# Operands of each product 64 bytes out of step, and another entry into the experts

### What is the reference?

```python
x = x + tanh(g_xattn[0]) * attention_16_heads(layernorm(x), ctx)          # Wq, Wk, Wv, Wo, 16 heads of 64
# 32 experts, width 128, top 8 of softmax(x @ gate_w.T), weights renormalised
n = layernorm(x)
for e in range(32):
    g, u = split(n @ gate_up_w[e].T)
    acc += (u * silu(g)) @ down_w[e].T * comb[:, e]
x = x + tanh(g_ffn[0]) * acc
# one head of 256, with biases
q, k, v = layernorm(x) @ Wq.T + bq, ctx @ Wk.T + bk, ctx @ Wv.T + bv
x = x + tanh(g_xattn[1]) * softmax(q @ k.T / 16) @ v
# 4 dense experts of width 512, top 2 of 4; router on layer_norm(h, rn_g, rn_b), h = layernorm(x)
hid = relu(layer_norm(h @ w1[e], ln_g[e], ln_b[e]))
out = layer_norm(sum over the top 2 of (hid @ w2[e]) * weight, on_g, on_b)
x = x + tanh(g_ffn[1]) * out
```

### Which lines change?

Spacer tiles of 64 bytes per partition (`half_line`) are put between tiles, so that activations of a product start at even and weights at odd multiples of 64 bytes within a partition. `CV` leaves the ring for bank `sc[1]`, and the dense router's logits (`L`) for `py[1]`. The product of the second attention's query weights with the keys (`query_keys`) moves from after the experts to before them, and the `Silu` table is loaded ahead of the first expert: the router's exponentials are formed from two `Silu` results and their quotient. Eight filler matmuls (`keep_warm(8)`) stand where the moved product was. The loads of `w1` follow pairs 6, 8, 10 and 12 (before: 6 to 9), those of `w2` follow all pairs (before: 10 to 13).

```diff
 DENSE_FROM = 22
+W1_AFTER = (6, 8, 10, 12)
 E1, H1 = 4, 512
...
 RING_JOBS = ([f"K{i}" for i in range(CH // 2)] + [f"Q{i}" for i in range(CH // 2)] + [f"V{n}" for n in range(4)]
-             + ["CK", "CV", "RS", "LG"]
-             + ["XC0", "XC1", "CP0", "CP1", "XD0", "XD1", "L"]
+             + ["CK", "RS", "LG"]
+             + ["XC0", "XC1", "CP0", "CP1", "XD0", "XD1"]
              + [f"Z{e}{h}" for e in range(E1) for h in range(2)])
...
     with ExitStack() as stack:
+        half_lines = itertools.count()
         def sb(name, shape, dt=F32, where=stack):
...
             return [sb(f"{name}_hi", shape, F32R, where), sb(f"{name}_lo", shape, F32R, where)]
+        def half_line(where=stack):
+            where.enter_context(nc.sbuf_tensor(f"half_line{next(half_lines)}", [P, 16], F32))
...
         aq = sb("aq", [P, KC, D])
+        half_line()
         ak_hi, av_hi = (sb(f"{n}_hi", [P, KC, D], F32R) for n in ("ak", "av"))
...
         ak, av = [ak_hi, ak_lo], [av_hi, av_lo]
+        half_line()
         ckT, cmT = sb("ckT", [P, KC, TOK]), sb("cmT", [P, KC, TOK])
...
         blog, brest, share = (sb(n, [P, TILES, EXPERTS]) for n in ("blog", "brest", "share"))
+        below, above = (sb(n, [P, TILES, EXPERTS]) for n in ("below", "above"))
+        minus_one = sb("minus_one", [P, 1])
         btop = sb("btop", [P, TILES, TOPK])
...
-        sb("pad", [P, 24])
         with ExitStack() as a:
...
             kT, qT = (sb(n, [P, CH, TOK], F32, a) for n in ("kT", "qT"))
+            half_line(a)
             oT_hi = sb("oT_hi", [P, CH, TOK], F32R, a)
...
             sb("under_wk", [P, KC, HD], F32, over_wq)
+            half_line(over_wq)
             oT_lo = sb("oT_lo", [P, CH, TOK], F32R, over_wq)
...
             oacc, xb, oz, out = (sb(n, [P, TILES, D], F32, d) for n in ("oacc", "xb", "oz", "outs"))
+            half_line(d)
+            half_line(d)
             stack.push(d.pop_all())
...
             silu = sb("silu", [P, 2, TOK], F32, b)
+            half_line(b)
             hx = pair("hx", [P, H_SLOTS, TOK], b)
...
             cp, cpT = (sb(n, [P, TILES, P], F32, c) for n in ("cp", "cpT"))
+            half_line(c)
             xdT = pair("xdT", [P, KC, TOK], c)
+            half_line(c)
             w2 = pair("w2", [P, E2S, HC1 * D], c)
+            half_line(c)
             ax = pair("ax", [P, 4, 2, TOK], c)
...
         taken |= {f"V{n}": (vs_done, n + 1) for n in range(4)}
-        taken |= {"CK": (ckm_out, KC), "CV": (cv_out, 1), "RS": (rsum_done, 1), "LG": (blog_done, 1), "L": (dlogits_done, TILES)}
+        taken |= {"CK": (ckm_out, KC), "RS": (rsum_done, 1), "LG": (blog_done, 1)}
         for t in range(TILES):
...
-        CONSTS = 4
+        CONSTS = 5
...
                     sp.wait_ge(o_done, TILES)
-                for name, first, landed in (("w1", RAW_SLOTS + 3, w1_in), ("w2", RAW_SLOTS + 7, w2_in)):
-                    if first <= p < first + E1:
-                        sp.dma_start(wd_raw[name][:, p - first, :], dram[name][p - first, :, :]).then_inc(landed, 16)
+                if p in W1_AFTER:
+                    e = W1_AFTER.index(p)
+                    sp.dma_start(wd_raw["w1"][:, e, :], dram["w1"][e, :, :]).then_inc(w1_in, 16)
+            for e in range(E1):
+                sp.dma_start(wd_raw["w2"][:, e, :], dram["w2"][e, :, :]).then_inc(w2_in, 16)
             for t in range(TILES):
...
             pool.memset(neghalf[:, :], -0.5).then_inc(const_done, 1)
-            pool.wait_ge(const_done, 3)
+            pool.memset(minus_one[:, :], -1.0).then_inc(const_done, 1)
+            pool.wait_ge(const_done, 4)
             pool.affine_select(out=ident[:, :], in_=ident[:, :], compare_op=ALU.not_equal, fill=1.0, base=0,
...
-            x_b_hi(0)
             for c in range(KC):
...
                                ).then_inc(ckm_out, 1)
+            x_b_hi(0)
+            act.wait_ge(const_done, CONSTS)
+            act.activation(warm[:, 0:1], neghalf[:, 0:1], ACT.Silu).then_inc(warm_done, 1)
             weights_hi(5)
             x_b_hi(1)
-            weights_hi(6)
-            act.wait_ge(blog_done, 1)
-            act.activation(bex, blog[:, :, :], ACT.Exp).then_inc(bex_done, 1)
-            act.wait_ge(const_done, CONSTS)
-            act.activation(warm[:, 0:1], neghalf[:, 0:1], ACT.Silu).then_inc(warm_done, 1)
+            act.wait_ge(cm_done, 1)
+            act.activation(cmT[:, :, :], sc[3][:, :].rearrange("p (c n) -> p c n", c=KC), ACT.Copy, scale=D ** -0.5).then_inc(ckm_out, 1)
...
                 act.activation(silu[:, e % 2, :], sc[e % 2][:, 0:TOK], ACT.Silu).then_inc(silu_done, 1)
+                if e == 0:
+                    weights_hi(SPLIT_SLOTS - 2)
+                    act.wait_ge(blog_done, 1)
+                    act.activation(below[:, :, :], blog[:, :, :], ACT.Silu).then_inc(bsilu_done, 1)
+                    act.activation(above[:, :, :], blog[:, :, :], ACT.Silu, scale=minus_one[:, 0:1]).then_inc(bsilu_done, 1)
                 if e == 1:
...
             second_hi(1)
-            act.wait_ge(cm_done, 1)
-            act.activation(cmT[:, :, :], sc[2][:, :].rearrange("p (c n) -> p c n", c=KC), ACT.Copy, scale=D ** -0.5).then_inc(ckm_out, 1)
             for t in range(TILES):
...
             x_b(1)
-            dve.wait_ge(job_done, done_value("CV"))
+            dve.wait_ge(job_done, done_value("RS"))
+            dve.tensor_copy(rsums[:, :, :], bank_of("RS")[:, 0:2 * E1].rearrange("p (n e) -> p n e", n=2)).then_inc(rsum_done, 1)
+            dve.wait_ge(cv_done, 1)
             dve.wait_ge(bv_done, 1)
-            dve.scalar_tensor_tensor(cv[:, :, :], bank_of("CV")[:, :].rearrange("p (t n) -> p t n", t=TILES), tg[:, 1:2],
+            dve.scalar_tensor_tensor(cv[:, :, :], sc[1][:, :].rearrange("p (t n) -> p t n", t=TILES), tg[:, 1:2],
                                      vec["bv"].unsqueeze(1).broadcast_to([P, TILES, D]), ALU.mult, ALU.add).then_inc(cv_out, 1)
             x_b_lo(1)
-            dve.wait_ge(job_done, done_value("RS"))
-            dve.tensor_copy(rsums[:, :, :], bank_of("RS")[:, 0:2 * E1].rearrange("p (n e) -> p n e", n=2)).then_inc(rsum_done, 1)
...
                 step(dve.tensor_reduce(bneg[:, :], logits, AX_X, ALU.max, negate=True))
-                dve.tensor_tensor(blog[:, :, :], logits, over(bneg, EXPERTS), ALU.add).then_inc(blog_done, 1)
+                dve.scalar_tensor_tensor(blog[:, :, :], logits, -1.0, over(bneg, EXPERTS), ALU.add, ALU.add).then_inc(blog_done, 1)
...
             def largest():
-                dve.wait_ge(bex_done, 1)
+                dve.wait_ge(bsilu_done, 2)
+                step(dve.reciprocal(above[:, :, :], above[:, :, :]))
+                step(dve.scalar_tensor_tensor(bex, below[:, :, :], -1.0, above[:, :, :], ALU.mult, ALU.mult))
                 for t in range(TILES):
...
             dve.wait_ge(rshift_done, TILES)
-            dve.wait_ge(job_done, done_value("L"))
-            for t in range(TILES):
-                dve.scalar_tensor_tensor(dlogits[:, t, :], bank_of("L")[:, t * E1:t * E1 + E1], rstd[:, r + t:r + t + 1],
+            dve.wait_ge(logits_done, 1)
+            for t in range(TILES):
+                dve.scalar_tensor_tensor(dlogits[:, t, :], py[1][:, t * E1:t * E1 + E1], rstd[:, r + t:r + t + 1],
                                          rshift[:, t, :], ALU.mult, ALU.add).then_inc(dlogits_done, 1)
...
             outs(1, 1)
-            out = turn("CV")
             pe.wait_ge(c_lo, 2)
-            for t in range(TILES):
-                ins = product(out[:, t * D:t * D + D], lambda p, k: ctx[p][:, k, at_tile(t)], lambda q, k: av[q][:, k, :], KC)
-            ins.then_inc(job_done, 1)
+            pe.wait_ge(exp_done, UNITS)
+            for t in range(TILES):
+                ins = product(sc[1][:, t * D:t * D + D], lambda p, k: ctx[p][:, k, at_tile(t)], lambda q, k: av[q][:, k, :], KC)
+            ins.then_inc(cv_done, 1)
             out = turn("RS")
...
+            def query_keys(c):
+                if c == 0:
+                    pe.wait_ge(aq_in, 16)
+                    pe.wait_ge(ckm_out, KC)
+                ins = product32(sc[3][:, c * TOK:c * TOK + TOK], lambda k: aq[:, k, c * P:c * P + P], lambda k: ckT[:, k, :], KC)
+                if c == KC - 1:
+                    ins.then_inc(cm_done, 1)
             router_logits(0)
+            query_keys(0)
             x_b(1)
+            query_keys(1)
...
                         continue
+                    if e == 1:
+                        pe.wait_ge((cv_out, ckm_out)[half], (1, KC + 1)[half])
                     if e >= 2:
...
-            pe.wait_ge(aq_in, 16)
-            pe.wait_ge(ckm_out, KC)
-            for c in range(KC):
-                ins = product32(sc[2][:, c * TOK:c * TOK + TOK], lambda k: aq[:, k, c * P:c * P + P], lambda k: ckT[:, k, :], KC)
-            ins.then_inc(cm_done, 1)
             pe.wait_ge(bq_done, 1)
...
```

(19 more changed lines are left out.)

### Where does the old version spend its time?

One profiled execution on the slowest core, in us unless ns is written; L12 is line 12 of the kernel. 1 busy time (PEld: TensorE's weight loads), 2 busy tenths in 40 slices (PEclk: granted clock), 3 DMA queues, 4 the chain that ended last, 5 costly groups with the idle time before them and its releaser, 6 DMA issues.

```text
span 170.5 us, 3361 instructions; the slowest of 8 cores (167.1 to 170.5 us)
## 1 busy us (share of the span) xinstructions
PE 156.2 (92%) x1170; PEld 145.3 (85%) x1170; DVE 113.9 (67%) x307; ACT 97.1 (57%) x236; POOL 105.9 (62%) x78
## 2 busy tenths in 40 slices
PE   7899699899959999999999999999899797999980
PEld 7689578689949999999999999999887686898960
DVE  0538686948341687777777776788864787898574
ACT  3057259998523666666666669943577206459400
POOL 2107989962785478888888888899449662121011
PEclk9999999999985899999999999999999999999999
DMA  4999998005053248999999981000000000000001
GB/s 128 287 300 315 305 321 293 7 3 187 0 185 99 89 125 256 284 308 290 332 300 288 344 278 42 4 0 0 0 0 6 0 0 0 4 2 0 0 0 62
DMA packets 6064, 23.20 MB, mean 136 GB/s; under 512 B 800, under 2 KB 1056, under 8 KB 5792
## 3 DMA queue, kind: packets, MB, share of 16 engines
q1 hardware_dynamic: 5904, 22.74, 42.5%
q10 hardware_dynamic: 144, 0.26, 0.5%
HBM read 22.73 MB, written 0.26 MB: 135 GB/s over the span
## 4 chain that ended last, share of the span: by engine, by line
PE 61%; POOL 12%; DVE 12%; issue 6%; ACT 4%; DMA 3%; DVEq 0%; POOLq 0%; ACTq 0%
PE sc L915 29%; PE ring L915 9%; PE py L915 7%; PE ring L909 5%; POOL moe_lo L310 4%; PE py L1188 4%; POOL wo_lo L332 3%; DMA ctxT<-in_ctxT 3%; DVE stats L558 3%; POOL rstd L302 2%; POOL wq_lo L322 2%; ACT z L526 1%; ACT a L538 1%; DVE wo_hi L612 1%; PE py L1202 1%
## 5 line engine op out<-in xcount | busy, mean ns | idle before, releaser
L310 POOL TENSOR_TENSOR moe_lo<-moe_raw,moe_hi 128x768 fp32r<-128x768 f32 x32 | 59.0, 1847 | 12.8 <-ACT moe_hi L370 11.8
L302 POOL TENSOR_TENSOR rstd<-ve,neghalf 128x1 f32<-128x1 f32 (+1 forms) x18 | 11.1, 619 | 41.1 <-DVE ve L563 40.8
L915 PE MATMUL sc<-xbT_hi,moe_hi 128*128 128x256 f32 x126 | 36.5, 289 | 0.0
L915 PE MATMUL sc<-xbT_lo,moe_hi 128*128 128x256 f32 x126 | 36.3, 288 | 0.0
L915 PE MATMUL sc<-xbT_hi,moe_lo 128*128 128x256 f32 x126 | 36.1, 287 | 0.0
L370 ACT ACTIVATE moe_hi<-moe_raw 128x768 fp32r<-128x768 f32 x32 | 27.5, 860 | 14.6 <-PE ring L915 7.4
L915 PEld LDWEIGHTS sc<-xbT_hi,moe_hi 128*128 128x128 f32 x126 | 24.7, 196 | 0.0
L915 PEld LDWEIGHTS sc<-xbT_lo,moe_hi 128*128 128x128 f32 x126 | 24.6, 195 | 0.0
L915 PEld LDWEIGHTS sc<-xbT_hi,moe_lo 128*128 128x128 f32 x126 | 24.6, 195 | 0.0
L742 DVE TENSOR_TENSOR hx_lo<-sc,hx_hi 128x256 fp32r<-128x256 f32 x32 | 13.6, 424 | 13.9 <-ACT hx_hi L480 13.6
L735 DVE TENSOR_TENSOR sc<-silu,sc 128x256 f32<-128x256 f32 x32 | 13.5, 421 | 4.5 <-ACT silu L472 4.1
(11 more groups left out here) (211 smaller groups left out, 425.5 us busy)
## 6 DMA issues: line engine op xcount, KB each, us to landing
moe_raw<-in_moe SPq DMA_DIRECT2D x16, 768.0 KB, 6.6
w_raw<-in_w SPq DMA_DIRECT2D x8, 512.0 KB, 8.1
wk<-in_wk SPq DMA_DIRECT2D x4, 256.0 KB, 5.6
wv<-in_wv SPq DMA_DIRECT2D x1, 1024.0 KB, 10.5
wo<-in_wo SPq DMA_DIRECT2D x1, 1024.0 KB, 13.6
wq<-in_wq SPq DMA_DIRECT2D x2, 256.0 KB, 7.6
wq<-in_wq SPq DMA_DIRECT2D x1, 512.0 KB, 8.6
small<-in_rows SPq DMA_DIRECT2D x1, 384.0 KB, 15.1
```

Of the source, the lines that this page charges most:

```text
L302: pool.tensor_tensor(rstd[:, n:n + k], ve[:, n:n + k], neghalf[:, 0:k], ALU.pow).then_inc(rstd_done, 1)
L310: pool.tensor_tensor(moe[1][:, s, :], moe_raw[:, e // 2 % RAW_SLOTS, e % 2, :], moe[0][:, s, :].bitcast(F32), ALU.subtract).then_inc(wlo_d ...
L915: ins = pe.matmul(out, stationary(p, k), moving(q, k), start=k == 0 and n == 0, stop=k == chunks - 1 and n == 2)
```

### What were the times without the change?

| | |
|---|---|
| time, median of 3 runs | 173.13 us (173.01 to 173.17) |
| profiled execution | 172.26 us, span 170.5 us on the slowest core |
| PE busy | 156.2 us (92%) x1170 |
| DVE / ACT / POOL busy | 113.9 (67%) / 97.1 (57%) / 105.9 us (62%) |
| expert weights, low part (POOL) | x32, mean 1847 ns |
| expert weights, high part (ACT) | x32, mean 860 ns |
| granted clock of TensorE, 20 to 45 / 45 to 54 / 54 to 58 / 58 to 70 us | 1.00 / 0.79 / 0.62 / 1.00 |
| share of the chain that ended last | PE 61%, POOL 12%, DVE 12%, issue 6%, ACT 4%, DMA 3% |

### What did the forecast say?

TensorE was taken to set the pace in the experts. Gains of 5.8 (layout), 0.2 (entry), 2.8 (clock), 0.3 (exit) and 0.6 (other products) sum to 9.7 us, giving 163.4 us, range 160.3 to 169.8.

### Did it help?

Change in run time: -2.4%.

The changed kernel takes 168.69 us (median; 168.2 to 170.9), before 173.12 us in the same comparison, or 4.4 us less; the ratio of the two is 0.976, 95% interval 0.973 to 0.979. The forecast was 163.4 us with a range of 160.3 to 169.8. In many executions of the experiments the cores of one die or of both had a granted clock of 0.81 to 0.87 over the whole kernel; they are left out throughout, and at 0.81 the experts took 79.1 us from the first gate to the last down product with all operands even as with the changed layout, so what is said of layouts holds for the full clock.

What follows compares the result with a forecast made beforehand.

Steps and rivals of the forecast that it cites:

- 10 ns a product for the layout: Experts' products on TensorE: unequal parity of the two operands saves 10 of 118.9 ns, 5.8 us for 576 products.
- no fall of the clock at the entry, 2.8 us: Entry into the experts: TensorE stays busy, the granted clock doesn't fall, and 40 products at the 118.9 ns pace save 2.8 us.
- the fill: Entry into the experts: the moved query-keys products fill the gap of the 1.40 us cv wait, so TensorE stays busy.
- the start of the experts, 0.2 us: Entry: the 1.40 us wait goes but query-keys products (1.89 us at the exit) fill it; first expert some 0.2 us sooner.
- the exit, 0.3 us: Behind the experts: the second tile's normalisation still starts at 126.72 us, so removing the query-keys products gives only about 0.3 us.
- the other products, 0.6 us: Dense router and first attention: products made cheaper by the layout give 0.6 us.
- the Silu table: Entry into the experts: the table is loaded earlier, off the path; no gain was counted.

### Why the direction was right and the size wrong

**The main causes.** The change made the kernel 4.4 us faster (173.12 to 168.69), not 9.7. Two things carry it: the removed wait at the entry into the experts, and the layout. With the router's old wait for cv put back into the changed kernel, its cores took 168.4 us in the mean instead of 165.5 (before 169.5), so that wait, and what the clock does behind it, is worth 2.9 us in that order of work. With the 64-byte shifts undone and all else kept they took 167.1 us, so the layout is worth 1.6 us. The route by Silu is worth 0.7 us (166.2 without it). Together these make 5.2 us, more than the 4 us by which the means differ, since each was undone alone and the exit gave back 0.2 to 0.3 us; that the waits at the entry also hide one another is likely, but no run shows how much. The new places of cv and of the dense router's logits and the later loads of w1 and w2 were not undone alone, so what they bring or cost stays open.

**The failed step: 10 ns a product for the layout.** The forecast took most of the 12 ns between the pace of 118.9 ns and the 106.7 ns of 256 columns at 2.4 GHz as one collision that unequal parity removes, and counted 5.8 us for 576 products. Measured, the twelve gate and up products of an expert went from 118.7 to 115 ns and the six down products to 117.5: 2.09 us an expert instead of 2.14. With the layout alone undone, the experts took 70.95 us from the first gate to the last down product instead of 69.50, so the term is 1.5 us. This is the mis-sized term, and most of the 5.3 us missing. That unequal parity speeds the products up was right. Two things were overlooked:
- The 106.7 ns of the stream weren't in reach. The trace before had the sign of it: the router's products, which stream only 32 columns, start 111 ns apart (48.98, 49.09, 49.20, 49.31), and 118.7 - 111 leaves 7.7 ns. This floor isn't sharp, since in rows of 24 products appended behind the kernel's output those of 32 and 128 columns came 107.9 to 111.7 ns apart. But the best arrangement of 256-column products in such rows still took 113.3 ns against 119.6, so 6.3 ns and not 10, and inside the kernel 3.5. What holds it above the floor stays open.
- The two operands aren't alike. In those rows, with every other engine idle, both operands at even multiples of 64 bytes took 119.6 ns, both at odd ones 120.0 (118.3 with the stationary one 128 bytes further), only the stationary odd 113.3, only the moving odd 117.9. In the changed kernel the expert's weights are odd: they are the stationary operand of gate and up, but the moving one of down. So a third of the products got the arrangement that brings under 2 ns. With the weights even and hx (the stationary operand of down) odd, down went from 0.71 to 0.68 us for six products and gate and up went back from 1.38 to 1.42 for twelve.

The Trainium skill, "TensorE: Matmul & The Clock Gate", Part 2, says that the weight load and the stream have independent read ports, and that "Loading the next tile's weights doesn't steal SBUF read bandwidth from the running matmul." By that, where the two operands lie against each other should make no difference; in these rows it did, 119.6 against 113.3 ns by addresses alone, and the measurement decides. Whether it is the read ports that get in each other's way, no run here shows. The Trainium skill, "SBUF — State Buffer", "Who interferes with whom", says that TensorE waits for no other engine's access to SBUF; there the trace agrees: copies on the three others left 119.6 and 113.3 ns as they were.

**Right: no fall of the clock at the entry, 2.8 us.** Before, the 1.40 us of idle time in front of the router's logits was followed by a granted clock of 0.50 (1.2 GHz) for about 7 us on six cores and for 2.4 and 3.4 us on the two others, whose experts took 71.7 and 72.0 us instead of 72.9 to 73.3. After, it is 1.00 (2.4 GHz) in this stretch on every core, and on the slowest core the stretch from the first gate product to the fourth expert fell from 8.65 to 6.31 us, 2.34 less. What is missing is a new wait. With the clock up, TensorE arrives before VectorE has finished the routing chain (53.51 to 55.51 us), and it stood idle for 0.41 us up to 56.12. A clock that falls for a short time costs little for the same reason: in the kernel with the query-keys product behind the experts again and no fillers, the three cores whose clock fell took 70.2 us for the experts and the five others 69.5, but only those five stood idle in front of the fourth expert, for 0.51 to 0.59 us.

**Half right: the fill.** The forecast was that the query-keys product fills the gap and so keeps the clock up. Without the fillers, the product in its new place and the product back behind the experts gave the same mean span, 165.3 us, though with the product back the clock fell on three cores of eight in the profiled execution. With the product in its new place but the wait restored, the clock fell on five and the mean span was 168.4 us. So it is the removed idle time that counts most; the fill steadies the clock and buys no time.

**Too small: the start of the experts, 0.2 us.** The first gate product came 0.73 us sooner on the slowest core (0.8 in the mean of cores). The forecast set the moved product against the 1.40 us wait alone. TensorE had a second idle time there, 0.56 us in front of the first gate product, and the product, which takes 1.68 us there, stands in that one too.

**Wrong sign: the exit, 0.3 us.** The forecast passed over the eight filler matmuls that take the place of the moved product. They are 16 passes on TensorE from 120.77 to 122.56 us, 1.79 us, as long as the product had taken there (124.20 to 125.93), and hold back the transposes behind them. From the last down product to the end it now takes 46.99 us, before 46.86 (47.1 and 46.8 in the mean); without the fillers it took 46.7 and 46.85. The 0.3 us were there to be had for the start of the second attention: its first score product starts 4.13 us behind the last down product before, 4.19 after and 3.82 without the fillers; little of it reached the end.

**Too large: the other products, 0.6 us.** The stretch behind the experts, where the dense layer's products also got the new layout, became no shorter as a whole; with the layout alone undone it took 47.3 us instead of 47.1, so the layout brought 0.2 us there. What it brought in the first attention was not measured.

**Put at nothing: the Silu table.** The forecast called the earlier table load off the path and credited it with no gain. Before, at the low clock, the late load was indeed hidden: TensorE had no idle time between 50.54 and 59.19 us. With the clock up it isn't: with Exp and the late load of 1.28 us back, TensorE waited 0.96 us for the product formed from the first expert's Silu result, and the cores took 0.7 us more.

### What carries over to other kernels?

Before a pace is credited with a gain, look for its floor in the same trace: products of a few columns show what is left when the stream is short. If operands are shifted against each other, shift the stationary one, and mind that one tile may be the stationary operand of one product and the moving one of the next. When an idle time goes and the clock stays up, look at once for the wait that TensorE reaches next, and check that fillers put in the place of removed work don't hold up what follows.

### What did the runs show of the hardware?

- In rows of 24 products appended behind the kernel's output, a product of 256 columns with its own 128-column weights takes 113.3 ns with the stationary operand at an odd and the moving at an even multiple of 64 bytes, 117.9 the other way round, 119.6 to 120.0 with both alike, but 118.3 with both odd and the stationary one 128 bytes further. A stationary operand 32 bytes off gave 118.3. Why the two ways round differ isn't settled.
- The same arrangement gave 113.3 ns in those rows but 115 ns for gate and up inside the kernel, and 118 ns in the first three experts (51.43 to 54.84 us), though with the roles swapped down products came at 113.3. Neither copies on the other engines nor the kernel's own three-pass form brought the difference back; it stays open.
- The same idle time and the same order of work let the clock fall on some cores and not on others: five of eight with the 1.5 us gap restored, three of eight with the product moved back, where the longest idle time at the entry is 0.57 us. In the kernel before, with 1.40 and then 0.56 us, it fell on all eight.
- In the rows of short products the granted clock fell although TensorE had no idle time: it was 1.00 at 204 to 207 us, 0.77 at 207.3 to 210.4 and 0.50 (its low level, 1.2 GHz) at 211 to 215. Before and during the fall the engine ran the two rows of 24 products that stream 32 columns.
